# Eigenvalues of a tridiagonal matrix: three counting passes and a cubic in the last cell, in place of five passes

**Trace summary.** The page is one execution under the profiler, slowest core; times in us unless marked ns, Lnnn a source line. Parts: engine busy times, 40 slices in busy tenths (PEclk is TensorE's granted clock), DMA queues, the critical chain, the costliest instruction groups (busy, mean ns, idle before and its releaser), DMA issues. The chain is left out here.

```text
span 4786.7 us, 57194 instructions
## 1 busy us (share of the span) xinstructions
PE 3332.2 (70%) x10847; PEld 2149.1 (45%) x10874; DVE 3754.8 (78%) x24070; ACT 1622.6 (34%) x5446; POOL 11.5 (0%) x16
## 2 busy tenths in 40 slices
PE   4777777777777767887756666544107898999859
PEld 3555555566665557776422222222003443432337
DVE  7989889999999999998989999999994313322457
ACT  2444443333333333332332222100142325433555
POOL 0000000000000000000000000000000000000000
PEclk6555555555555555555988788766558999999879
DMA  0000000000000000000000000000002000000001
GB/s 9 1 1 1 1 1 1 1 1 1 1 1 1 1 1 1 1 1 1 1 1 1 1 1 1 1 1 1 0 0 61 1 0 0 0 0 0 1 0 36
DMA packets 14152, 16.12 MB, mean 3 GB/s; under 512 B 571, under 2 KB 10214, under 8 KB 13798
## 3 DMA queue, kind: packets, MB, share of 16 engines
q1 hardware_dynamic: 13798, 12.48, 1.0%
HBM read 8.28 MB, written 4.19 MB: 3 GB/s over the span
## 5 line engine op out<-in xcount | busy, mean ns | idle before, releaser
L231 PE MATMUL ps<-dot_parts,ones 128*128 128x2 f32 x766 | 224.6, 363 | 355.0 <-DVE dot_parts L407 354.0
L231 PEld LDWEIGHTS ps<-dot_parts,ones 128*128 128x128 f32 x766 | 191.8, 311 | 542.2 <-DVE dot_parts L407 541.5
L211 PE MATMUL ps<-ident,vectors 128*128 128x128 f32 x1148 | 344.3, 438 | 125.6 <-DVE vectors L460 125.6
L656 ACT ACTIVATE sturm_signs<-sturm_products,sign_bias 128x576 bf16<-128x576 f32 x160 | 124.0, 775 | 580.3 <-DVE products_mark L683 580.3
L277 ACT ACTIVATE refl<-ps,tiny 128x1 f32<-128x1 f32 x511 | 133.4, 261 | 521.2 <-PE ps L221 340.0
L1553 PE MATMUL ps<-h_features,WihT 128*128 128x512 f32 (+1 forms) x504 | 285.6, 725 | 11.5 <-ACT gates L1576 10.4
L356 DVE CUSTOM_DVE_ANT_0 products<-ps,UT 128x511 f32<-128x511 f32 (+58 forms) x589 | 257.9, 479 | 34.3 <-PE ps L211 30.6
L211 PEld LDWEIGHTS ps<-ident,vectors 128*128 128x128 f32 x1148 | 191.5, 213 | 158.8 <-DVE vectors L460 158.2
L291 ACT ACTIVATE vectors<-WihT,refl 128x4 f32<-128x4 f32 (+2 forms) x383 | 115.0, 300 | 430.5 <-DVE refl L413 376.9
L356 DVE CUSTOM_DVE_ANT_0 products<-ps,U 128x499 f32<-128x499 f32 (+62 forms) x559 | 240.0, 471 | 26.5 <-PE ps L211 23.1
L738 DVE TENSOR_TENSOR sturm_products<-x_times_p,e_times_p 128x64 f32<-128x64 f32 x1120 | 245.1, 219 | 0.0
(11 more groups left out here) (550 smaller groups left out, 9133.0 us busy)
## 6 DMA issues: line engine op xcount, KB each, us to landing
out_dram<-x SPq DMA_DIRECT2D x16, 256.0 KB, 2.3
adj<-in_adj_dram SPq DMA_DIRECT2D x1, 1024.0 KB, 5.7
l2w_in<-in_L_gnn_W_dram SPq DMA_DIRECT2D x2, 128.0 KB
Wqkv<-in_L_gnn_Wqkv_dram SPq DMA_DIRECT2D x1, 192.0 KB
L_gnn_W<-in_L_gnn_W_dram SPq DMA_DIRECT2D x2, 64.0 KB
L_gnn_Wg<-in_L_gnn_Wg_dram SPq DMA_DIRECT2D x2, 64.0 KB
x<-in_x_dram SPq DMA_DIRECT2D x4, 0.5 KB
L_gnn_Wo<-in_L_gnn_Wo_dram SPq DMA_DIRECT2D x1, 64.0 KB
```

Of the source, the lines that this page charges most:

```text
L211: ins=nc.tensor.transpose(XR[:,t*P:(t+1)*P],XG[:,t,X_:X_+1].broadcast_to([P,P]),ident[:])
L231: nc.tensor.matmul(dots(m),ones[:],dp[:],start=True,stop=True).then_inc(dot_ps,1)
```

**Timings so far.**

- median of 3 runs: 4786.02 us (4784.54 to 4787.99)
- the profiled execution, from its first to its last instruction: 4786.7 us
- PE busy: 3332.2 us, 70%
- DVE busy: 3754.8 us, 78%
- ACT busy: 1622.6 us, 34%
- mean granted TensorE clock: 0.679

**Reference program.**

```python
def reference(x, adj, ...):
    h = jnp.maximum(_layernorm(x, axis=-1), 0.0)
    x = x + _L0_gnn_ref(h, adj, ...)      # spectral layer, below
    h = jnp.maximum(_layernorm(x, axis=-1), 0.0)
    x = x + _L1_gnn_ref(h, adj, ...)      # two graph layers and an LSTM over windows
    h = jnp.maximum(_layernorm(x, axis=-1), 0.0)
    x = x + _L2_gnn_ref(h, adj, ...)      # graph aggregation and two batchnorm layers
    h = jnp.maximum(_layernorm(x, axis=-1), 0.0)
    x = x + _L3_gnn_ref(h, adj, ...)      # masked causal attention
    return x

def _L0_gnn_ref(features, A, W1, b1, W2, b2):
    deg = jnp.sum(A, axis=0) + jnp.sum(A, axis=1) - jnp.diagonal(A)
    d_inv_sqrt = jnp.where(deg > 0, jax.lax.rsqrt(deg), 0.0)
    L = jnp.diag(deg) - A
    L_norm = d_inv_sqrt[:, None] * L * d_inv_sqrt[None, :]
    _, U = jnp.linalg.eigh(L_norm)
    agg = jnp.einsum('mn,bnd->bmd', U.T, features)
    h = jax.nn.relu(agg @ W1 + b1)
    out = h @ W2 + b2
    return jnp.einsum('nm,bmd->bnd', U, out)
```

**Modification.** SWEEPS becomes 2, so there are three passes in all. The last pass also sums, block by block, the exponents of the factors by which the products were rescaled. With them the values of the characteristic polynomial at the 8 points of a cell are brought to one scale. Four neighbouring points around the cell that holds the root are picked by flags; a cubic goes through their values, a start is set from the counts at the ends of the cell and the eigenvalue's rank among them, and two Newton steps, each held inside the cell, give the root. This replaces the midpoint of the last cell.

```diff
--- before.py
+++ after.py
@@ -519,7 +519,7 @@
 
 GRID=32
 EV_M=GRID//NT
-SWEEPS=4
+SWEEPS=2
 LEVELS=5
 LANES=1+LEVELS
 LEAF=N>>LEVELS
@@ -531,6 +531,9 @@
 E2_FLOOR=1e-17
 POWER_BITS=0x7f000000
 SIGN_BIAS=2.0**-126
+ONE_BITS=float(0x3f800000)
+WINDOWS=EV_M-3
+COUNT_OUT=2.0**20
 
 FACTOR_STEPS=22
 FACTOR_START=2
@@ -546,6 +549,7 @@
         bias=sb1("sign_bias",[P,1]); sign=half_width("sturm_signs",[P,2,(BLK+1)*G2]); same=half_width("sign_kept",[P,2,BLK*G2]); ident_b=half_width("ident_flags",[P,P])
         tot=sb1("sturm_total",[P,8,GRID]); up=sb1("scale_up",[P,1]); down=sb1("scale_down",[P,1]); up2=sb1("scale_up_squared",[P,1])
         nb=sb1("n_below",[P,NT]); mark=sb1("products_mark",[P,2]); crow=sb1("count_rows",[P,P*GRID]); cmp=sb1("count_below",[P,P*GRID]); kept_rows=sb1("count_signs",[P,P*GRID]); gacc=sb1("sign_sums",[P,NT]); k_half=sb1("index_and_half",[P,NT])
+        sc_bits=sb1("scale_exponents",[P,G2]); rel=sb1("relative_exponent",[P,NT,EV_M]); rel_bits=c.enter_context(nc.sbuf_tensor("relative_scale",[P,NT,EV_M],mybir.dt.int32)); fs=sb1("polynomial_at_points",[P,NT,EV_M]); emin=sb1("least_exponent",[P,NT]); first_pt=sb1("window_start",[P,NT]); pick=sb1("window_flags",[P,NT,WINDOWS]); picked=sb1("window_products",[P,4,NT,WINDOWS]); fv=sb1("window_values",[P,4,NT]); cub=sb1("cubic",[P,16,NT]); cnt=sb1("cell_counts",[P,2,NT,EV_M]); ends_=sb1("cell_end_counts",[P,6,NT])
         step=sem("sturm_step"); points=sem("points_ready"); xd_ready=sem("x_less_d_ready"); swp=sem("sturm_row"); io=sem("grid_iota"); ready=sem("products_ready"); signed=sem("signs_ready"); paired=sem("signs_paired"); squared=sem("signs_squared"); counted=sem("signs_counted"); gcount=sem("grid_counted"); gps=sem("grid_ps"); scaled=sem("neg_d_scaled"); grid_copied=sem("grid_copied"); gsum=sem("grid_summed")
         BLOCKS=N//2//BLK
         ACC=psum[6]; PAIR=psum[4:6]
@@ -681,6 +685,10 @@
                     xd_of=lambda h,u: XD[h%4][:,u:2*BLK-u:2*BLK-1-2*u]
                     def mark_rows():
                         nc.vector.memset(mark[:],0.0).then_inc(ready,1)
+                    def sum_exponents(h):
+
+                        if h==0: r.inc(nc.vector.tensor_copy(sc_bits[:],bits(sc[:])))
+                        else: r.inc(nc.vector.tensor_tensor(sc_bits[:],sc_bits[:],bits(sc[:]),ALU.add))
                     v.wait_ge(xd_ready,s*BLOCKS+1)
                     for h in range(BLOCKS):
                         first,last=h==0,h==BLOCKS-1
@@ -740,13 +748,15 @@
 
                             if u==1 and not first:
                                 mark_rows()
-                            elif u==BLK-2:
+                            if s==SWEEPS and u==2 and not first: sum_exponents(h-1)
+                            if u==BLK-2:
                                 r.inc(nc.vector.tensor_scalar(bits(pw[:].rearrange("p i k -> p (i k)")),bits(poly[:,h%2,u-1:u+1].rearrange("p i k -> p (i k)")),POWER_BITS,POWER_BITS,ALU.bitwise_and,ALU.bitwise_xor))
                                 pw_at=r.at()
                     v.wait_ge(swp,max(p_at,sc_at))
                     r.inc(nc.vector.scalar_tensor_tensor(out=older[:],in0=poly[:,1,BLK-1],scalar=SIGN_BIAS,in1=sc[:],op0=ALU.add,op1=ALU.mult))
                     v.wait_ge(swp,p_at)
                     mark_rows()
+                    if s==SWEEPS: sum_exponents(BLOCKS-1)
                     v.wait_ge(signed,s*BLOCKS+BLOCKS-1)
                     r.inc(nc.vector.tensor_tensor(poly[:,0,0],poly[:,1,BLK],sc[:],ALU.mult))
                     v.wait_ge(swp,r.at())
@@ -815,10 +825,81 @@
                         k.inc(nc.vector.tensor_scalar(tot[:,1,g*EV_M:(g+1)*EV_M],tot[:,2,g*EV_M:(g+1)*EV_M],k_index[:,g:g+1],None,ALU.is_le))
                     v.wait_ge(step,k.at())
                     link(nc.vector.tensor_reduce(nb[:],tot[:,1].rearrange("p (g m) -> p g m",g=NT),AX.X,ALU.add))
-                    link(nc.vector.scalar_tensor_tensor(out=lo[:],in0=nb[:],scalar=h[:,0:1],in1=lo[:],op0=ALU.mult,op1=ALU.add))
-                    link(nc.vector.tensor_scalar(h[:],h[:],1.0/(EV_M+1),None,ALU.mult))
-                link(nc.vector.tensor_scalar(jh[:,0:1],h[:],(EV_M+1)/2.0,None,ALU.mult))
-                link(nc.vector.tensor_scalar(lam[:],lo[:],jh[:,0:1],down[:,0:1],ALU.add,ALU.mult))
+                    if s<SWEEPS:
+                        link(nc.vector.scalar_tensor_tensor(out=lo[:],in0=nb[:],scalar=h[:,0:1],in1=lo[:],op0=ALU.mult,op1=ALU.add))
+                        link(nc.vector.tensor_scalar(h[:],h[:],1.0/(EV_M+1),None,ALU.mult))
+
+                by_group=lambda a: a.rearrange("p (g m) -> p g m",g=NT)
+                q=lambda i: cub[:,i]
+                tt=nc.vector.tensor_tensor; ts=nc.vector.tensor_scalar; stt=nc.vector.scalar_tensor_tensor
+                BELOW,ABOVE,JUMP,RANK,TMP,TMP2=(ends_[:,i] for i in range(6))
+                at_most=tot[:,1]
+                k.inc(ts(cnt[:,0],by_group(at_most),-1.0,COUNT_OUT,ALU.add,ALU.mult))
+                link(ts(cnt[:,1],by_group(at_most),COUNT_OUT,None,ALU.mult))
+                k.inc(tt(cnt[:,0],cnt[:,0],by_group(tot[:,2]),ALU.add))
+                link(tt(cnt[:,1],cnt[:,1],by_group(tot[:,2]),ALU.add))
+                k.inc(nc.vector.tensor_reduce(BELOW,cnt[:,0],AX.X,ALU.max))
+                link(nc.vector.tensor_reduce(ABOVE,cnt[:,1],AX.X,ALU.min))
+                k.inc(ts(TMP,BELOW,0.0,None,ALU.is_lt))
+                link(ts(TMP2,ABOVE,COUNT_OUT,COUNT_OUT,ALU.is_lt,ALU.mult))
+                k.inc(tt(TMP,TMP,k_index[:],ALU.mult))
+                link(tt(TMP2,TMP2,k_index[:],ALU.add))
+                k.inc(tt(BELOW,BELOW,TMP,ALU.max))
+                link(ts(TMP2,TMP2,1.0,None,ALU.add))
+                link(tt(ABOVE,ABOVE,TMP2,ALU.min))
+                k.inc(tt(RANK,k_index[:],BELOW,ALU.subtract))
+                link(tt(JUMP,ABOVE,BELOW,ALU.subtract))
+                link(nc.vector.reciprocal(TMP,JUMP))
+                link(stt(out=RANK,in0=RANK,scalar=0.5,in1=TMP,op0=ALU.add,op1=ALU.mult))
+                S_,LO_,HI_,D1,D2,E1,C3,C2,C2X2,C1,T,U_,W_,R_=range(14)
+                k.inc(ts(first_pt[:],nb[:],-1.0,1.0,ALU.add,ALU.max))
+                link(tt(rel[:],by_group(sc_bits[:,0:GRID]),by_group(sc_bits[:,GRID:G2]),ALU.add))
+                k.inc(ts(first_pt[:],first_pt[:],float(WINDOWS),None,ALU.min))
+                link(nc.vector.tensor_reduce(emin[:],rel[:],AX.X,ALU.min))
+                k.inc(tt(pick[:],jj[:,0:WINDOWS].unsqueeze(1).broadcast_to([P,NT,WINDOWS]),first_pt[:].unsqueeze(2).broadcast_to([P,NT,WINDOWS]),ALU.is_equal))
+                link(tt(rel[:],rel[:],emin[:].unsqueeze(2).broadcast_to([P,NT,EV_M]),ALU.subtract))
+                k.inc(tt(q(LO_),nb[:],first_pt[:],ALU.subtract))
+                link(ts(rel[:],rel[:],-1.0,ONE_BITS,ALU.mult,ALU.add))
+                k.inc(ts(q(HI_),q(LO_),1.0,None,ALU.add))
+                k.inc(tt(q(S_),q(LO_),RANK,ALU.add))
+                link(ts(rel_bits[:],rel[:],0.0,None,ALU.max))
+                link(tt(fs[:],by_group(tot[:,0]),rel_bits[:].bitcast(F32),ALU.mult))
+                for i in range(4):
+                    k.inc(tt(picked[:,i],fs[:,:,i:i+WINDOWS],pick[:],ALU.mult))
+                v.wait_ge(step,k.at())
+                link(nc.vector.tensor_reduce(fv[:],picked[:],AX.X,ALU.add))
+                k.inc(tt(q(D1),fv[:,1],fv[:,0],ALU.subtract))
+                k.inc(tt(q(D2),fv[:,2],fv[:,1],ALU.subtract))
+                link(tt(q(E1),fv[:,3],fv[:,2],ALU.subtract))
+                k.inc(tt(q(E1),q(E1),q(D2),ALU.subtract))
+                link(tt(q(D2),q(D2),q(D1),ALU.subtract))
+                link(tt(q(E1),q(E1),q(D2),ALU.subtract))
+                k.inc(ts(q(C3),q(E1),1.0/6,None,ALU.mult))
+                k.inc(tt(q(C2X2),q(D2),q(E1),ALU.subtract))
+                k.inc(stt(out=q(C1),in0=q(D2),scalar=-0.5,in1=q(D1),op0=ALU.mult,op1=ALU.add))
+                v.wait_ge(step,k.at())
+                k.inc(ts(q(C2),q(C2X2),0.5,None,ALU.mult))
+                link(stt(out=q(C1),in0=q(E1),scalar=1.0/3,in1=q(C1),op0=ALU.mult,op1=ALU.add))
+                for _ in range(2):
+                    link(tt(q(T),q(C3),q(S_),ALU.mult))
+                    k.inc(stt(out=q(W_),in0=q(T),scalar=3.0,in1=q(C2X2),op0=ALU.mult,op1=ALU.add))
+                    link(tt(q(U_),q(T),q(C2),ALU.add))
+                    k.inc(tt(q(W_),q(W_),q(S_),ALU.mult))
+                    link(tt(q(U_),q(U_),q(S_),ALU.mult))
+                    k.inc(tt(q(W_),q(W_),q(C1),ALU.add))
+                    link(tt(q(U_),q(U_),q(C1),ALU.add))
+                    k.inc(ts(q(T),q(W_),0.0,None,ALU.is_equal))
+                    link(tt(q(U_),q(U_),q(S_),ALU.mult))
+                    k.inc(tt(q(W_),q(W_),q(T),ALU.add))
+                    link(tt(q(U_),q(U_),fv[:,0],ALU.add))
+                    link(nc.vector.reciprocal(q(R_),q(W_)))
+                    link(tt(q(U_),q(U_),q(R_),ALU.mult))
+                    link(tt(q(S_),q(S_),q(U_),ALU.subtract))
```

(5 more changed lines are left out.)

**Predicted.** It took VectorE's chain of small dependent operations to bound the kernel where the change acts: 4786.0 - 310.8 (two passes) + 0.5 (exponent sum) + 13 (tail) = 4489 us, 8 times in 10 between 4475 and 4505.

**Effect.** New time over old: 0.9376, so faster.

The changed kernel takes 4486.83 us (median of 4 runs, 4486.65 to 4489.15), the kernel before 4786.11 us on the same chip: a ratio of 0.9376, with a 95% interval of 0.9363 to 0.939. That is 299.3 us less. The profiled execution spans 4487.3 us.

What follows compares the result with a forecast made beforehand.

Steps and rivals of the forecast that it cites:

- the two passes taken out: Refinement passes in the eigenvalue stage: two that go lie wholly on the path, 2 x 155.4 = 310.8 us removed.
- the sum of exponents: Last pass, VectorE: 32 operations in the gap behind the addition of u=2, about 0.5 us; 4.5 us at full steps.
- the stages behind at another clock: Stages after the eigenvalues: TensorE's clock may differ once they start 297 us earlier; ten microseconds allowed either way.
- VectorE's chain: Refinement pass: small dependent VectorE operations, one behind the other, bound the kernel; 155.4 us from pass to pass.
- TensorE only follows: Refinement pass: TensorE, like ScalarE and DMA, follows VectorE's chain; no size given.
- The tail: Behind the last pass: about 80 small operations, some 48 waiting; adds 13 us.
- 10.6 and 3.5 less 0.8 us: Behind the last pass: 48 waiting steps at 0.22 us, 32 others at 0.10 to 0.13, less four short operations that go.
- a clock at half speed through the whole second half: TensorE's clock in the second half: strongest way to slower, some 5300 us; no row points to it; slower given 0.01.

**Why the prediction was right.**

The prediction was 4489 us; 4486.8 us were measured. It put 310.8 us to the two passes taken out, added 0.5 us for the sum of exponents and 13 us for the cubic, and allowed for the stages behind at another clock. It spoke of ten microseconds either way, while its range of 4475 to 4505 us is 14 below and 16 above.

**Main cause: two of the four refinement passes are gone, and each was on the path for its full length.** The passes followed each other at 155.4 us in the trace of the kernel before and at 155.2 us in that of the changed one. The eigenvalue stage shrank from 797.4 to 497.9 us, which is the whole difference of the spans. With the two passes taken out of the kernel before, and neither sum nor cubic put in, it took 4471.3 us in place of 4777.9 on the same chip. That is 306.6 us by medians; by its trace the eigenvalue stage was 310.2 us shorter than in a trace of the kernel before.

**What paces a pass: VectorE's chain, as predicted, but not all of it.** The waits in the window of the last pass of the changed kernel:

```profile
ACT sturm_signs L660 <- DVE products_mark L687: 114.2, 32, 11.8
...
DVE e_times_p L706 <- PE ps L574: 2.1, 1, 2.1
DVE sturm_total L778 <- PE ps L606: 1.2, 1, 1.2
```

ScalarE waits 114 us for VectorE; VectorE waits for TensorE twice, at the two ends of a pass. In between, a run of the changed kernel with one of TensorE's matmuls done twice in each block left the recurrence at 146.57 us. The wait at the start is real path time, though: the doubled matmul stretched it from 2.4 to 5.8 us in the last pass and from 5.1 to 8.3 us in the first, and the eigenvalue stage from 498.1 to 504.6 us. The prediction had said that TensorE only follows, and in these waits it does not. This did no harm, since the 155.4 us were read from pass to pass and had these waits in them.

**The sum of exponents: 0.3 us, predicted 0.5.** The recurrence of the last pass took 146.57 us with the sum and 146.27 without it. An operation of 128x64 between an addition and the multiplication that waits for it leaves that distance at 0.27 us against 0.25 without it. Moved a few operations up, into a stretch where VectorE issues one operation every 0.135 us, the same 31 operations made the recurrence 3.8 us longer. It is the place that makes it nearly free.

**The tail: 11.4 us net, predicted 13.** This is the term that was mis-sized. (The prediction's own parts, 10.6 and 3.5 less 0.8 us for four operations that go, make 13.3; it wrote 13.) The count was right: from the last reduction to the tail's last operation the trace has 48 steps behind a wait and 32 without one, as predicted. But the prices were those of larger tiles, 0.22 us behind a wait at 128x32 and 0.10 to 0.13 without one, while most of the tail works on 128x4, where they are 0.19 to 0.20 and 0.08 us. So the waiting steps came to about 9.7 us and the others to about 2.7, 12.35 in all. The error is 1.6 us, most of the 2.2 us by which the prediction was off.

On this the Trainium skill, page "VectorE: DVE Perf Modes", section "The DRAIN you can't avoid", says of a chain of eight `tensor_copy` that a semaphore after each costs nothing extra, and also that a next operation which nothing holds back starts before the pipeline is empty. With the second this trace agrees: at 128x4 an operation without a wait starts 0.08 us behind the one before, which still runs (it takes 0.16 us). With the first it disagrees for tiles as small as these, since behind a wait the step is 0.195 us. The measurement decides: here a wait adds 0.11 to 0.12 us to the 0.08 us of an operation, and the 48 waits make nearly half of the tail.

**The clock: no effect that the trace shows.** The stages behind the eigenvalues took 1722.9 us in place of 1723.9, at a mean granted clock of 0.83 both times, though they started 298 us earlier. The prediction had named one way to a slower kernel, a clock at half speed through the whole second half, and some 5300 us for it, which it worked out from no row. That clock did not come.

**What stays open.** On another chip the difference was 293.1 us by medians and 300.7 us by the two profiled spans, with 298.7 us of it in the eigenvalues. The kernel before has executions from 4775 to 4785 us there, and the traces do not tell in which stage the shorter ones save time. By medians of one chip the passes taken out alone gave 306.6 us and the tail and sum alone cost 16.1 us, where the traces show 310.2 and 11.6; this too is not explained.

**What to carry to other kernels.**

Where a stage is one chain of short dependent operations, price a whole repetition from start to start, with its end waits in it, and a change in the count of repetitions comes out close: 310.8 us were priced here, and the 299.5 us measured, with the 11.4 of the tail and the 0.3 of the sum, make 311.2. Put an addition to such a chain between an operation and the one that waits for it, where 31 additions cost 0.3 us here, and not in a stretch that VectorE issues without a gap, where they cost 4.1. Price a tail of tiny operations by how many of them wait for the one before, with the step read at their own tile size.

**What was not expected of the hardware.**

The length of a pass varies by the speed of the matmuls at its start. In the trace of the kernel before, the third refinement pass began with a wait of 3.08 us and took 156.1 us, the fourth with a wait of 1.82 us and took 155.0. The timeline of TensorE at these two starts:

```profile
2748.14 5.75 PE L568 MATMUL ps<-neg_d,ident 128*128 128x512 f32 x8
2753.73 3.60 PE L570 MATMUL ps<-points,ident 128*128 128x512 f32 x8
```

```profile
2904.28 4.49 PE L568 MATMUL ps<-neg_d,ident 128*128 128x512 f32 x8
2908.60 3.60 PE L570 MATMUL ps<-points,ident 128*128 128x512 f32 x8
```

The same eight matmuls (L568) took 5.75 us once and 4.49 us the other time, and the matmuls of the points (L570) had to stand behind them. The mean granted clock was 0.62 in the first of these stretches and 0.80 in the second, 0.50 just before both and 1.00 just behind both. So the clock rose from its lower level to its upper one while they ran, and earlier the second time.

With more work for TensorE its matmuls were shorter on average. In the second pass, with one of the matmuls doubled in each block, the granted clock was 0.94 in place of 0.83, and the busy time rose from 98.5 to only 109.5 us, with 277 matmuls in the trace in place of 221; the clock has two levels, 1.2 and 2.4 GHz, and more of the pass ran at the upper one. The Trainium skill, page "TensorE: Matmul & The Clock Gate", section "Part 1: The HAM clock gate", has it that the idle state is the throttled one and activity releases it; by that rule, the trace agrees.
